# Two value groups of an attention prologue change places with the transposes of a weight

## The diff under test

On TensorE the groups 4, 5 and 6 now run one after the other ahead of qu's two halves (`turn_weights(2)` and `(3)`), and group 7 alone follows them; before, group 4 ran ahead and 5, 6 and 7 behind. On ScalarE the drain of group 6 comes ahead of the move of qu's first half (`move_weights(2)`) instead of behind it. VectorE's program stays as it is.

```diff
@@ TensorE
             value_rest(2)
             value_rest(3)
-            value_group(4)
+            for k in range(4, 7):
+                value_group(k)
             turn_weights(2)
             turn_weights(3)
-            value_group(5)
-            value_group(6)
             value_group(7)
             turn_weights(4)
             turn_weights(5)
@@ ScalarE
             move_weights(0)
-            for k in range(0, 6, 2):
+            for k in range(0, 8, 2):
                 move_values(k)
             move_weights(2)
-            move_values(6)
             move_weights(4)
```

## What the kernel has to compute

```python
xn = layernorm(x)
qu, ku, vu, q, k, v = split(xn @ w_qkv)             # 6 x 8 heads x 128; w_qkv is 128 x 6144
quku = qu @ ku.T * scale ; qk = q @ k.T * scale
la = where(causal, 0, sigmoid(quku))
su = la_block @ vu_block                              # for each block of 128 keys
p = softmax(where(causal, qk, -inf) - silu(su))
x = x + layernorm((p @ v) @ w_out)
x = x + layernorm(shared_expert(layernorm(x)) + routed_experts(layernorm(x)))
```

## Where the time went without the edit

| | |
|---|---|
| median of 3 executions | 130.05 us |
| the profiled execution's own time | 129.96 us |
| its span, slowest core (2) | 128.2 us |
| spans of the 8 cores | 127.2 to 128.2 us |
| granted TensorE clock, core 2 | 1.000 |
| TensorE busy | 120.9 us, 94% |
| VectorE busy | 94.2 us, 73% |
| ScalarE busy | 88.9 us, 69% |
| GpSimd busy | 49.4 us, 39% |
| chain of waits from 0 to 50 us: time under the transfer of qu (to 13.46 us) | 11.08 us |
| idle of TensorE ahead of qu's transposes on the cores 0, 1, 3, 4, 5, 6, 7 | 0.35, 0.77, 0.22, 0.36, 0.66, 0.53, 0.36 us |
| start of two matmuls of 512 columns back to back, group 6, core 2 | 15.31 and 15.54 us |

### One profiled run, no edit

One profiled execution on the slowest core, in us unless ns is written; L12 is line 12 of the kernel. 1 busy time (PEld: TensorE's weight loads), 2 busy tenths in 40 slices (PEclk: granted clock), 3 DMA queues, 4 the chain that ended last, 5 costly groups with the idle time before them and its releaser, 6 DMA issues.

```text
span 128.2 us, 2657 instructions; the slowest of 8 cores (127.2 to 128.2 us)
## 1 busy us (share of the span) xinstructions
PE 120.9 (94%) x909; PEld 114.1 (89%) x909; DVE 94.2 (73%) x317; ACT 88.9 (69%) x236; POOL 49.4 (39%) x84
## 2 busy tenths in 40 slices
PE   6999799999999999999999999999999999999950
PEld 6876599988889999999999989999899999999940
DVE  0768267586896989586887899899774687964993
ACT  4047345777697899889895885865958865798510
POOL 6400000080233646465646475515600275249200
PEclk9999999999999999999999999999999999999999
DMA  3899996091000000000000000000000000001001
GB/s 87 163 228 281 311 310 179 2 314 22 5 5 0 0 0 5 0 0 0 0 5 3 0 0 3 0 5 3 0 0 0 5 0 0 0 0 43 5 0 41
DMA packets 7773, 6.49 MB, mean 51 GB/s; under 512 B 560, under 2 KB 6736, under 8 KB 7760
## 3 DMA queue, kind: packets, MB, share of 16 engines
q1 hardware_dynamic: 7616, 6.26, 18.5%
q10 hardware_dynamic: 144, 0.07, 0.2%
HBM read 6.06 MB, written 0.26 MB: 49 GB/s over the span
## 4 chain that ended last, share of the span: by engine, by line
PE 79%; DMA 9%; DVE 6%; ACT 2%; SPq 1%; issue 1%; POOL 1%; DVEq 0%
PE bank L525 14%; PE bank L527 14%; PE bank L526 13%; PE bank L805 10%; DMA vp_mid<-in_w_qkv 9%; PE bank L642 6%; PE bank L611 6%; PE bank L854 4%; PE bank L838 3%; PE bank L658 2%; PE bank L599 1%; PE bank L621 1%; DVE work L1301 1%; DVE late L1474 1%; PE bank L748 1%
## 5 line engine op out<-in xcount | busy, mean ns | idle before, releaser
L987 ACT ACTIVATE work<-work,neg_max 128x512 f32<-128x512 f32 (+3 forms) x32 | 17.7, 555 | 8.3 <-DVE neg_max L1301 8.3
L438 POOL TENSOR_SCALAR work<-work,row_inv 128x512 f32<-128x512 f32 (+3 forms) x32 | 17.0, 536 | 16.8 <-DVE row_inv L1309 16.8
L1061 ACT ACTIVATE vu<-bank,b 128x256 f32<-128x256 f32 x32 | 14.1, 476 | 4.4 <-PE bank L527 4.4
L805 PE MATMUL bank<-w,vu 128*128 128x128 f32 x116 | 16.4, 276 | 0.0
L1301 DVE CUSTOM_DVE_ANT_0 work<-bank,work 128x512 f32<-128x512 f32 (+3 forms) x32 | 14.9, 481 | 1.8 <-POOL work L429 1.5
L805 PEld LDWEIGHTS bank<-w,vu 128*128 128x128 f32 x116 | 14.7, 191 | 0.2
L1474 DVE SCALAR_TENSOR_TENSOR late<-bank,qu_t,late 128x128 f32<-128x128 f32 x40 | 11.5, 344 | 3.2 <-PE bank L805 3.1
L1245 DVE TENSOR_TENSOR p_lo<-bank,p_hi 128x384 fp32r<-128x384 f32 (+2 forms) x26 | 12.2, 491 | 1.1 <-ACT p_hi L999 1.0
L642 PE MATMUL bank<-ident,work 128*128 128x128 f32 x80 | 11.9, 275 | 0.1
L999 ACT ACTIVATE p_hi<-bank 128x384 fp32r<-128x384 f32 (+2 forms) x26 | 10.8, 455 | 0.5 <-PE bank L642 0.3
L423 POOL TENSOR_TENSOR rstd<-var_eps,half_power 128x2 f32<-128x2 f32 x7 | 4.9, 704 | 15.8 <-DVE var_eps L1219 15.6
(11 more groups left out here) (177 smaller groups left out, 373.2 us busy)
## 6 DMA issues: line engine op xcount, KB each, us to landing
work<-in_w_qkv SPq DMA_DIRECT2D x2, 512.0 KB, 7.4
w<-in_w_qkv SPq DMA_DIRECT2D x2, 512.0 KB, 12.8
late<-in_eW SPq DMA_DIRECT2D x1, 960.0 KB
w<-in_eW SPq DMA_DIRECT2D x1, 960.0 KB
vp_mid<-in_w_qkv SPq DMA_DIRECT2D x1, 512.0 KB, 11.1
vp_last<-in_w_qkv SPq DMA_DIRECT2D x1, 512.0 KB, 11.8
late<-in_w_out SPq DMA_DIRECT2D x1, 512.0 KB, 13.4
x_in<-in_x SPq DMA_DIRECT2D x1, 256.0 KB, 3.1
```

Of the source, the lines that this page charges most:

```text
L438: g.tensor_scalar(probs(u, c), probs(u, c), row_inv[:, c:c + 1], 1.0, ALU.mult, ALU.mult).then_inc(s["row_normed"], 1)
L805: last = mm(YE_BANK[k % len(YE_BANK)][:, tile(t)], hidden[:, e, tile(t)], w2[:, e, :], start=True, stop=True)
L987: a(probs(u, c), probs(u, c), ACT.Exp, bias=neg_max[:, c:c + 1], scale=-1.0, accum_out=row_sum[:, c:c + 1]).then_inc(s["row_exped"], 1)
L1061: a(hidden[:, e, 0:w], HID_BANK[k % len(HID_BANK)][:, 0:w], ACT.Relu, bias=b1[:, e:e + 1]).then_inc(s["hid_ready"], 1)
```

## On the chip

Change in run time: -0.87%.

The changed kernel took 0.9913 of the time of the kernel before, with a 95% interval of 0.9892 to 0.9935: 1.13 us less out of 129.91 us, which was the median of the kernel before in these runs. The median of the changed kernel over all its six executions is 129.06 us.

A forecast was written before the change was run, and what follows sets the result against it. TensorE was taken to hold the end on the slowest core. Closing its two holes, 1.01 + 0.26 = 1.27 us, less a tenth for pipeline switches, gave 128.9 us, range 128.4 to 129.7.

The forecast's parts named there:

- the first hole: TensorE between group 4's last matmul (12.22 us) and qu's first transpose (13.46), released by qu's transfer: 1.01 us lost, to close.
- The gain lasts to the end: After the changed stretch: later work hangs on TensorE, so the gain, 1.27 us before the deduction, should last to the end.
- The second hole: TensorE ahead of group 7, waiting for VectorE to drain group 5 from the shared bank: 0.26 us lost, to close.
- The tenth taken off for pipeline switches: On TensorE: a tenth deducted from the 1.27 us summed for the two holes.
- All cores should end near 127 us and the slowest sets nothing new: Other cores idled only 0.22 to 0.77 us at the first hole, with spans shorter by about that difference.
- The way to a slower kernel: q's transfer lands late, holes reopen ahead of its transposes, qu's 0.37 us delay comes on top: 130.4 us.

## Review

### Why the prediction was right

The forecast was 128.9 us, between 128.4 and 129.7, 1.15 us less than the 130.05 us before; the median is 129.06 us and the ratio 0.9913, which is 1.13 us less. The mechanism held. Some of its steps were off in size or cause, and that the total came so close is partly luck.

- **The main cause: TensorE idled twice in a stretch where it alone sets the pace, and independent value groups now fill the first hole and give the second wait time to end.** The first hole lay between value group 4 and the transposes of the weight qu, the second ahead of group 7, which takes the PSUM bank of group 5. From the start of group 4 to q's first transpose TensorE took 4.44 to 5.08 us on the eight cores before and 3.62 to 3.65 us after, on average 1.09 us less, against a measured ratio of 0.9913 (1.13 us). With TensorE's part of the change alone the stretch was 3.64 or 3.65 us and the ratio 0.9926 (0.9905 to 0.9948); with ScalarE's part alone it stayed at 4.48 to 4.99 us and the ratio at 0.9996.
- **"The gain lasts to the end": held, within 0.1 us.** From q's first transpose to the end of the span every core took 111.3 to 111.5 us, before, after and in every experiment. So what is saved ahead of that point is saved for good, and nothing later took it back.
- **The first hole's size (1.01 us on the slowest core) was right for that core, its cause was told only for that core.** It was put down to qu's transfer. In the kernel before that ended the hole on two of the eight cores; on the other six it was VectorE's drain of group 3, whose bank the transposes take. On the slowest core itself the drain alone would have held the transposes until about 13.11 us instead of 13.46 (estimated from its start at 12.28, 0.68 us of copying and the 0.15 us seen behind it elsewhere), so without a late transfer some 0.66 us of the hole would have stayed. With VectorE draining group 3 ahead of ku's second half, qu's transposes began 1.04 us after group 4 on the five cores where qu had landed, and right behind the landing, 1.15 to 1.58 us after group 4, on the other three. The hole lasts until the later of a bank's drain and a transfer. Filling it with work that needs neither works for both, which is why the gain did not hang on the cause.
- **The second hole was mis-sized: 0.26 us predicted, 0.38 measured.** With group 7 put in another bank and nothing else changed, the time from qu's to q's transposes fell from 3.34 to 3.38 us to 2.96 to 2.99 on every core. The prediction counted the wait (a start 0.49 us behind the last one, where 0.23 is the pace) and left out the restart: the next matmul followed after 0.34 us instead of 0.23. The first hole had a smaller restart: behind it qu's eight transposes took 0.85 us to the next group, against 0.79 in the changed kernel. On core 2, the slowest before, the stretch fell by 1.46 us (5.08 to 3.62), not 1.27; 1.01 + 0.06 + 0.38 us account for 1.45 of it.
- **The tenth taken off for pipeline switches has no source in the runs.** TensorE changes between value groups and transposes as often in the new order as in the old one, and each such change costs the same in both: the second matmul of a group behind transposes starts 0.31 or 0.32 us after the first. The switches took nothing from the gain, and the restarts added to it.
- **"All cores should end near 127 us and the slowest sets nothing new": half held.** The stretch now takes the same time on every core, so a core's span is set by when group 4 starts on it. In the profiled execution the spans were 126.5 to 127.5 us and the slowest core was a new one: the right half of ku and vu landed at about 11.05 us there, and group 4 started at 12.52 us, against 11.26 to 11.76 us before. In the other three executions that the ratio uses the cores ended between 126.3 and 127.1 us, as forecast. The late start is not the change's doing: with only ScalarE's order changed, and with only two copies of VectorE exchanged, group 4 started as late as 12.27 and 12.28 us on one core.
- **The total is near the forecast partly by luck.** The forecast took the holes of the slowest core less a tenth, 1.15 us. The stretch of that core in fact gave 1.46 us, the average core 1.09, and the measured 1.13 lies by the average. The restarts left out and the tenth taken off made the forecast too low for that core, while counting on its gain alone, and not on when group 4 starts on each core, made it too high for the whole. No run separates these parts.
- **The way to a slower kernel did not come.** It was a late transfer of q. The latest landing of q after the change was 15.24 us (core 1, issue and time to landing added), and its transposes started there at 16.16 us, behind no wait.
- **Group 6 is a reserve, not a source of the gain.** With group 5 alone ahead of qu's transposes the ratio was 0.9902 (0.9880 to 0.9925), and the stretch 3.63 to 3.65 us on seven of eight cores. On the eighth it took 3.93 us: VectorE had begun late to drain group 3, until about 13.27 us, and the transposes started at 13.42, though qu had landed at 12.93. In the changed kernel four of eight cores would by an estimate have had such a hole of about 0.3 us without group 6, three for the drain and one for the transfer.

### What to carry to other kernels

Where one engine sets the pace and waits in a load phase, look on every core for what ends the wait, then move work that depends on neither cause into it: here 0.69 us of it, one group, closed a hole of transfer or drain on seven of eight cores and gave a shared bank the time to be drained. Count a hole by the distance of starts over it and behind it, since the restart adds to the wait. Then compare a stretch with fixed ends on all cores, rather than spans of one execution, whose spread comes from transfers ahead of it.

### What was not expected of the hardware

- The restart of TensorE after a wait of 0.26 us cost 0.11 us more: the second matmul of 512 columns behind the wait started 0.34 us after the first, against 0.22 or 0.23 us in a stream without the wait. It is not the wait alone that does this: behind transposes, without any wait, the same step took 0.31 or 0.32 us. The granted clock from 11 to 17 us was 1.00 on all cores.
- The landing of the same transfers differs between cores by more than the holes they make: in the changed kernel qu landed between 11.53 and 13.93 us on the eight cores. These 2.4 us are twice what the change gained.
